# The second projection of a mixture-of-experts feed-forward, transposed and summed in PSUM

### What is the reference?

```python
def _swiglu(h):
    a, b = jnp.split(h, 2, axis=-1)
    return silu(a) * b
hs = jnp.einsum('bsd,ndf->nbsf', x, sw1) + sb1[:, None, None, :]
shared_out = jnp.einsum('nbsf,nfd->bsd', _swiglu(hs), sw2) + sb2.sum(0)
probs = softmax(x @ gate_w + gate_b, axis=-1)
topk_probs, topk_idx = top_k(probs, 2)
cw = jnp.sum(one_hot(topk_idx, 8) * topk_probs[..., None], axis=2)
hr = jnp.einsum('bsd,edf->ebsf', x, rw1) + rb1[:, None, None, :]
out_e = jnp.einsum('ebsf,efd->ebsd', _swiglu(hr), rw2) + rb2[:, None, None, :]
return shared_out + jnp.einsum('ebsd,bse->bsd', out_e, cw)
```

### What does the change do?

The order of experts becomes shared first (`ORD`). The second projection has the split weights w2h, w2l stationary and the gated rows moving, split in high (ScalarE) and low (VectorE) halves, as three f32r matmuls of 512 columns. The shares are multiplied into the gated rows on GpSimd before that; for this the transposed shares are written to DRAM and read back to all 128 partitions, two experts a DMA. All nine experts and the biases are summed in one PSUM bank; the sum is copied by ScalarE, transposed back by TensorE and added to x in one operation. TensorE now runs three experts' first projections ahead, and the next group's gate and rows are prepared earlier.

```diff
+            def shares_to_all(k, g, par):
+                sp_.wait_ge(s["f_ctc%d" % k], g + 1)
...
+                sp_.dma_start(cw_dram[par], cwT[0:NE].rearrange("e t p -> e (t p)")).then_inc(s["f_wr%d" % k], 16)
+                sp_.wait_ge(s["f_wr%d" % k], 16 * (g + 1))
+                for j in range(NE // CH):
+                    e = slice(j * CH, (j + 1) * CH)
+                    sp_.dma_start(cwB[:, par, e, :], cw_dram[par, e].unsqueeze(0).broadcast_to([P, CH, GT])
+                                  ).then_inc(broadcast_in(par, j * CH), 16)
...
+                def weigh(g, p, par, turn):            # GpSimd
...
+                    pool.wait_ge(s["f_g%d" % k], i + 1)
+                    pool.wait_ge(broadcast_in(par, e), 16 * (turn + 1 + k * NG // 2))
+                    reached(pool, s["f_lo%d" % k], i - 1)
+                    pool.tensor_tensor(gw[:, o, :], gf[:, o, :], cwB[:, par, e, :], ALU.mult).then_inc(s["f_w%d" % k], 1)
...
+                def high(g, p, par):                   # ScalarE
...
+                    act.activation(gh[:, o, :], gf[:, o, :] if p == 0 else gw[:, o, :],
+                                   ACT.Copy).then_inc(s["f_hi%d" % k], 1)
...
+                def output(g, p, par):                 # TensorE
...
+                        pe.matmul(PS[:, 4, :], b2[:], cwT[:].rearrange("e t p -> e (t p)"), start=True, stop=False)
+                    pe.wait_ge(s["f_lo%d" % k], g * NX + p + 1)
+                    mm3(pe, PS[:, 4, :], w2h[:, e, :], w2l[:, e, :], gh[:, o, :], gl[:, o, :],
+                        start=False, stop=(p == NX - 1)).then_inc(s["f_o%d" % k], 1)
+
+                def back(g):
...
                     for t in range(G4):
                         c = slice(t * P, (t + 1) * P)
-                        if e == NX - 1:
-
-                            pe.matmul(PS[:, 4 + o, c], cwT[:, t, :], b2[:], start=True, stop=False)
-                        m = pe.matmul(PS[:, 4 + o, c], gf[:, o, c], w2s[:, e, :], start=(e != NX - 1), stop=True)
-                    m.then_inc(s["f_o%d" % k], 1)
+                        m = pe.transpose(PS[:, 5, c], yTs[:, c], ident)
+                    m.then_inc(s["f_yb%d" % k], 1)
...
+                def low(g, p, par):                    # VectorE
...
+                    dve.wait_ge(s["f_hi%d" % k], i + 1)
+                    reached(dve, s["f_o%d" % k], i - 1)
+                    dve.tensor_tensor(gl[:, o, :], gf[:, o, :] if p == 0 else gw[:, o, :], fp(gh[:, o, :]),
+                                      ALU.subtract).then_inc(s["f_lo%d" % k], 1)
...
+                    for p in range(NX):                # VectorE's order within a group
+                        chain(1)
+                        if p + 1 < NX or n_after > 0:
+                            low(g, p, par)
+                        chain(2)
...
+                        if p == 2 and not first:
+                            add(g - 1)
+                        if p + 3 < NX or n_after > 0:
+                            multiply(g, p, par)
+                        chain(1)
```

More of the change, by code:

```diff
@@ L64, in hybrid_block_kernel @@
         half = sb("half", [P, T])
-        w2s = sb("w2s", [F, NX, D])
+        w2h = sb("w2h", [F, NX, D], f32r)
+        w2l = sb("w2l", [F, NX, D], f32r)
         w1h = sb("w1h", [P, NX, 2 * F], f32r)
@@ L133, in hybrid_block_kernel @@
         w1s = part(0, [NX, 2 * F])
+        w2s = part(0, [NX, D])
         at[:] = [0, 0]
@@ L173, in hybrid_block_kernel @@
         dec = sb("dec", [P, 2, 3, HT, H])
[L176 to L179, removed]
+        ORD = (NE,) + tuple(range(NE))
+        GT = G4 * P
         GN = 19
+        CH = 2
         at[:] = [0, 0]
@@ L185, in hybrid_block_kernel @@
         frs = sb("frs", [P, G4])
-        fxh = part(1, [2, G4 * P])
-        fxl = part(1, [2, G4 * P])
-        fxn = part(0, [G4, D])
-        fxf = part(0, [G4 * P])
-        wsum = part(0, [2, NA, G4 * P])
+        fxh = part(1, [2, GT])
+        fxl = part(1, [2, GT])
+        gh = kh[:].rearrange("p (o n) -> p o n", o=2)
+        gl = kl[:].rearrange("p (o n) -> p o n", o=2)
+        cwB = part(0, [2, NE, GT])
+        fxn = part(0, [G4, D])
+        fxf = part(0, [GT])
+        sil = part(0, [2, GT])
+        gf = part(0, [2, GT])
+        gw = part(0, [2, GT])
+        yTs = part(0, [GT])
         fnm = sb("fnm", [P, G4])
@@ L195, in hybrid_block_kernel @@
         cwT = sb("cwT", [NX, G4, P])
-        sil = part(0, [2, G4 * P])
-        gf = part(0, [2, G4 * P])
+        cw_dram = nc.dram_tensor("cw_rows", (2, NE, GT), f32).ap()
         PS = ctx.enter_context(nc.psum_tensor("PS", [P, 8, 512], f32))
@@ L209, in hybrid_block_kernel @@
             names += [n + str(k) for n in """f_bn f_ag f_ve f_rs f_nm f_xn f_tr f_xh f_xf f_xl f_gl f_lg f_th f_cw f_ct
-                f_ctc f_h f_s f_g f_o f_x f_xa f_as f_xw""".split()]
+                f_ctc f_h f_s f_g f_w f_hi f_lo f_o f_yc f_yb f_x f_wr""".split()]
+            names += ["f_c%s%d" % (n, k) for n in "abcd"]
         s = {n: sem(n) for n in names}
@@ L221, in reached, with broadcast_in, slot_ahead @@
                 eng.wait_ge(sm, value)
[L223 to L230, removed]
+        def broadcast_in(par, e):
+            return s["f_c%s%d" % ("abcd"[e // CH], par)]
+        def slot_ahead(g, p, par, d):
+            p += d
+            if p >= NX:
+                g, p, par = g + 1, p - NX, 1 - par
+            if p < 0:
+                g, p, par = g - 1, p + NX, 1 - par
+            return g, p, par, (par * NX + p) % 2
         def mm3(pe, dst, ah, al, bh, bl, start=True, stop=True):
@@ L250, in _, with store @@
                 sp_.wait_ge(s["ld_x"], 16 * (b + 1))
[L252 to L255, removed]
+            def shares_to_all(k, g, par):
+                sp_.wait_ge(s["f_ctc%d" % k], g + 1)
+                for j in range(NE // CH):
+                    reached(sp_, broadcast_in(par, j * CH), 16 * (k * NG // 2 + g // 2))
+                reached(sp_, s["f_w%d" % k], (g - 1) * NE)
+                sp_.dma_start(cw_dram[par], cwT[0:NE].rearrange("e t p -> e (t p)")).then_inc(s["f_wr%d" % k], 16)
+                sp_.wait_ge(s["f_wr%d" % k], 16 * (g + 1))
+                for j in range(NE // CH):
+                    e = slice(j * CH, (j + 1) * CH)
+                    sp_.dma_start(cwB[:, par, e, :], cw_dram[par, e].unsqueeze(0).broadcast_to([P, CH, GT])
+                                  ).then_inc(broadcast_in(par, j * CH), 16)
+            def store(g):
+                sp_.wait_ge(s["f_x1"], g + 1)
+                sp_.dma_start(o_dram[g * G4:(g + 1) * G4].rearrange("t p d -> p t d"),
+                              X[:, g * G4:(g + 1) * G4, :]).then_inc(s["o_done"], 16)
+            for g in range(NG):
+                shares_to_all(0, g, g % 2)
+            for g in range(NG):
+                shares_to_all(1, g, g % 2)
+                if g > 0:
+                    store(g - 1)
+            store(NG - 1)
             sp_.wait_ge(s["o_done"], 16 * NG)
@@ L302, in rows_lo, with group @@
                     pool.wait_ge(s["f_xf%d" % k], g + 1)
+                    reached(pool, s["f_h%d" % k], (g - 1) * NX)
                     pool.tensor_tensor(fxl[:, par, :], fxf, fp(fxh[:, par, :]), ALU.subtract).then_inc(s["f_xl%d" % k], 1)
[L305 to L320, removed]
+                def weigh(g, p, par, turn):
+                    if p + 2 >= NX and par == 1:
+                        turn = turn + 1
+                    g, p, par, o = slot_ahead(g, p, par, 2)
+                    if p == 0:
+                        return
+                    e, i = ORD[p], g * NX + p
+                    pool.wait_ge(s["f_g%d" % k], i + 1)
+                    pool.wait_ge(broadcast_in(par, e), 16 * (turn + 1 + k * NG // 2))
+                    reached(pool, s["f_lo%d" % k], i - 1)
+                    pool.tensor_tensor(gw[:, o, :], gf[:, o, :], cwB[:, par, e, :], ALU.mult).then_inc(s["f_w%d" % k], 1)
+                def group(g, par, n_after, turn):
+                    for p in range(NX):
+                        if p + 2 < NX or n_after > 0:
+                            weigh(g, p, par, turn)
+                        if p == 1 and n_after > 1:
+                            power(g + 2)
+                        if p == 6 and n_after > 1:
+                            rows_lo(g + 2, par)
                 power(0)
@@ L324, in experts @@
                 power(1)
-                group(0, 0, False, False)
-                group(1, 1, False, False)
+                rows_lo(1, 1)
+                weigh(0, -1, 0, 0)
+                group(0, 0, 2, 0)
+                group(1, 1, 2, 0)
                 with pool.Fori(1, NG // 2 - 1) as i:
[L328 to L331, removed]
+                    group(2 * i, 0, 2, i)
+                    group(2 * i + 1, 1, 2, i)
+                group(NG - 2, 0, 1, NG // 2 - 1)
+                group(NG - 1, 1, 0, NG // 2 - 1)
             experts(0)
@@ L498, in gate_t @@
```

(252 more changed lines are left out.)

10 lines of the change are left out of this document (6 added, 4 removed).

### Where does the old version spend its time?

How to read it: one execution, slowest core, us unless ns; L and a number is a source line. 1 busy time by engine, 2 the same in 40 slices (tenths; PEclk the granted TensorE clock), 3 DMA queues, 4 the chain that set the end, 5 groups by cost and what they waited for, 6 DMA issues and landing times.

```text
span 1744.4 us, 32875 instructions
## 1 busy us (share of the span) xinstructions
PE 1589.4 (91%) x9756; PEld 1374.9 (79%) x9756; DVE 1284.1 (74%) x3819; ACT 948.5 (54%) x2037; POOL 642.3 (37%) x634
## 2 busy tenths in 40 slices
PE   4999999799999999978788888788787999999998
PEld 3888888688888888867677777677676888888887
DVE  4677676567767767658888888888975677677675
ACT  2555555454555555545655655655654545555554
POOL 0210100123232222235766776676772232322222
PEclk9999999989999999977989888998998999999999
DMA  5000000000000000000000000000000000000000
GB/s 156 1 1 0 0 0 0 1 1 2 0 0 0 0 0 0 1 1 1 1 1 0 0 0 0 0 0 0 0 1 1 13 7 12 12 7 11 12 12 13
DMA packets 21441, 11.71 MB, mean 7 GB/s; under 512 B 1633, under 2 KB 21254, under 8 KB 21382
## 3 DMA queue, kind: packets, MB, share of 16 engines
q1 hardware_dynamic: 17340, 8.66, 1.7%
q10 hardware_dynamic: 4042, 2.33, 0.5%
HBM read 6.78 MB, written 4.19 MB: 6 GB/s over the span
## 4 chain that ended last, share of the span: by engine, by line
PE 73%; DVE 12%; issue 8%; ACT 5%; DVEq 1%; POOL 0%; DMA 0%; ACTq 0%; SPq 0%; POOLq 0%
PE PS L799 16%; PE PS L234 10%; PE PS L236 10%; PE PS L235 10%; PE PS L721 7%; PE PS L798 3%; DVE AF L1398 3%; PE PS L733 3%; PE PS L959 2%; PE PS L958 2%; PE PS L768 2%; ACT L621 1%; PE PS L945 1%; PE PS L761 1%; PE PS L697 1%
## 5 line engine op out<-in xcount | busy, mean ns | idle before, releaser
L506 ACT ACTIVATE AF<-PS,b1n 128x512 f32<-128x512 f32 x288 | 198.3, 688 | 367.8 <-PE PS L236 363.4
L1249 DVE SCALAR_TENSOR_TENSOR AF<-PS,b1n,AF 128x512 f32<-128x512 f32 x288 | 215.1, 747 | 228.8 <-ACT AF L506 225.8
L799 PEld LDWEIGHTS PS<-w2s,AF 128*128 128x128 f32 x2304 | 313.9, 196 | 44.5 <-DVE AF L1249 5.9
L799 PE MATMUL PS<-w2s,AF 128*128 128x128 f32 x2304 | 342.3, 286 | 1.2 <-DVE AF L1249 1.2
L310 POOL TENSOR_TENSOR AF<-AF 128x512 f32<-128x512 f32 x128 | 163.8, 1280 | 361.0 <-ACT AF L519 280.0
L234 PE MATMUL PS<-AR,w1h 128*128 128x512 f32 x576 | 259.6, 451 | 0.0
L236 PE MATMUL PS<-AR,w1l 128*128 128x512 f32 x576 | 235.9, 409 | 0.0
L235 PE MATMUL PS<-AR,w1h 128*128 128x512 f32 x576 | 233.8, 406 | 0.0
L1398 DVE SCALAR_TENSOR_TENSOR AF<-AF,cw 128x512 f32<-128x512 f32 x192 | 168.3, 877 | 17.2 <-ACT AF L583 16.1
L1259 DVE SCALAR_TENSOR_TENSOR X<-PS,cwt,X 128x128 f32 (+1 forms) x512 | 157.9, 340 | 0.0
L519 ACT ACTIVATE AF<-PS,cwt 128x128 f32<-128x128 f32 x512 | 145.5, 373 | 0.4 <-PE PS L799 0.4
(11 more groups left out here) (236 smaller groups left out, 3501.7 us busy)
## 6 DMA issues: line engine op xcount, KB each, us to landing
X<-in_L_attn_a_Q_dram SPq DMA_DIRECT2D x8, 512.0 KB, 3.8
out_dram<-X SPq DMA_DIRECT2D x16, 256.0 KB, 2.3
AF<-in_L_ffn_rw_dram ACTq DMA_DIRECT2D x1, 1024.0 KB
w2s<-in_L_ffn_rw_dram ACTq DMA_DIRECT2D x1, 512.0 KB
AF<-in_L_attn_b_W_in_dram ACTq DMA_DIRECT2D x1, 384.0 KB
mk<-in_masks_dram SPq DMA_DIRECT2D x1, 256.0 KB, 3.1
wos<-in_L_attn_b_W_out_dram ACTq DMA_DIRECT2D x1, 128.0 KB
AF<-in_L_ffn_sw_dram ACTq DMA_DIRECT2D x1, 128.0 KB
```

The source lines that it names most:

```text
L506: act.activation(sil[:, o, :], PS[:, 2 * o, :], ACT.Silu, bias=b1[:, e, 0:1]).then_inc(s["f_s%d" % k], 1)
L799: m = pe.matmul(PS[:, 4 + o, c], gf[:, o, c], w2s[:, e, :], start=(e != NX - 1), stop=True)
L1249: dve.scalar_tensor_tensor(gf[:, o, :], PS[:, 2 * o + 1, :], b1[:, e, 1:2], sil[:, o, :], ALU.add, ALU.mult).then_inc(s["f_g%d" % k], 1)
```

### What were the times without the change?

| | |
|---|---|
| time, median of three runs | 1743.99 us (1741.29 to 1746.32) |
| the profiled execution: span | 1744.4 us |
| TensorE busy | 1589.4 us, 91% |
| VectorE busy | 1284.1 us, 74% |
| ScalarE busy | 948.5 us, 54% |
| GpSimd busy | 642.3 us, 37% |
| TensorE busy, 400 to 650 us (first feed-forward) | 249.61 of 250 us, granted clock 0.97 |
| VectorE / ScalarE / GpSimd busy, same stretch | 178.35 / 136.53 / 71.39 us |
| TensorE busy, 700 to 1290 us (state-space layer) | 496.23 of 590 us, granted clock 0.89 |
| chain that ended last | TensorE 73%, VectorE 12%, issue 8%, ScalarE 5% |

### What was predicted before the run?

The prediction took the feed-forwards, bound by TensorE before, to be slowed by VectorE and GpSimd excluding each other: 27 us a group, 32 groups at 1.3 us more, 42 us, 1786 us. It predicted 1785 us, range 1675 to 1870.

### What happened to the run time?

Change in run time: +4.1%.

The changed kernel took 1811.43 us, against 1741.58 us for the kernel before (medians of five runs each): a ratio of 1.0406, with a 95% interval of 1.0382 to 1.043. The profiled execution had a span of 1818.0 us.

A forecast was written before the change was run, and what follows sets the result against it.

The forecast's parts named there:

- TensorE saves, and would need about 23 us a group instead of 25.6: Feed-forward stages: split matmuls replacing f32 output matmuls and a cheaper bias, less four added transposes, cut TensorE to about 23 us.
- A VectorE operation that starts during a GpSimd operation ends with it: Feed-forward stages: GpSimd's 1.29 us share multiplications and VectorE's 0.68 us subtractions for the low parts exclude each other.
- About half of the nine turns take 3.4 us and the others 2.4, so a group takes 27: Feed-forward group: turns with gate steps between multiplication and subtraction make 15 us, the others 11; with the final add 27.
- 32 groups at 1.3 us more make 42 us: Both feed-forward stages, 16 groups each: the longer groups add 42 us to the kernel, giving 1786 us.
- The broadcasts of the shares should not show: Feed-forward stages: the broadcasts of the shares run ahead and should add no visible time.
- The way to a faster kernel, 1660 us, if the subtractions mostly begin ahead of GpSimd: Feed-forward stages: GpSimd hides under the products, TensorE's 23 us a group hold, time 1660 us; chance of faster 0.35.

### Why the forecast of a slower kernel was right

The main cause is that GpSimd's multiplications by the shares and VectorE's operations with two operands in SBUF exclude each other. With the shares left out of the sum and GpSimd's multiplication, its result unused, cut to 4 columns, the kernel took 1668.23 us; with the same unused multiplication 512 columns wide it took 1814.21 us. Nothing but the width differs, and in the wide form VectorE's products waited for GpSimd's result only twice, 2.8 us in all. The 146 us between the two are twice the loss of the change, 1811.43 against 1741.58 us.

- **TensorE saves, and would need about 23 us a group instead of 25.6.** Right: with the narrow unused multiplication a group took 23.0 us. The three split matmuls of 512 columns took 0.69 us, forecast 0.70, and the bias 1.05 us, forecast 0.85. (The forecast's own terms add up to 23.5 us, not 23.)
- **A VectorE operation that starts during a GpSimd operation ends with it.** Right. Four gate steps a group (VectorE's small operations that compute the next group's shares) took 1.12 to 1.28 us instead of 0.19, and the subtractions for the low parts 0.87 instead of 0.69. "SBUF — State Buffer" of the Trainium skill, under "Who interferes with whom", says that a VectorE instruction with two SBUF inputs contends with a GpSimd instruction that reads SBUF, and that whichever comes second is blocked. The traces agree, with a gate step of 1.25 us and a GpSimd multiplication of 1.80 us. The same section of the Trainium skill says that a VectorE instruction with at most one SBUF input does not contend, outside certain fast modes. The product of the gated rows, which reads its hidden units from PSUM, agrees: it took its 0.75 us inside a GpSimd operation.
- **About half of the nine turns take 3.4 us and the others 2.4, so a group takes 27.** Right in the first part: five turns (from one product to the next) in a row took 16.1 us a group, forecast 15, with VectorE at work in 16.27 us of a stretch of 16.71, so there VectorE's turns did set the pace. In four of the five it was a gate step and not the subtraction that sat out the multiplication. The other four turns took 11.3 us, forecast 11, but 2.8 each in place of 2.4, and for that the forecast had no term: the held gate steps delayed the shares, and TensorE, in order, stood 2.8 us a group for them, then ran about 3 us at 1.2 GHz. So 27.4 us a group came near the forecast partly by luck. With the gate steps done in fewer turns TensorE's wait for the shares vanished and the kernel took 1768.11 us, 43 us less; but an estimated 37 us less time was held there too, so what TensorE's order costs by itself stays open.
- **32 groups at 1.3 us more make 42 us.** Mis-sized: the profiled executions differ by 57 us within the two feed-forwards, and by 74 in all. The profiled execution of the changed kernel was 8 us over the median of its five, so a part of the 74 is scatter. Of the other 17 us, 5 lie ahead of the first product, where two groups are now prepared instead of one, and 12 between the last product of the first feed-forward and the first of the second (574.8 us before, 586.5 after). The forecast had no term for either, and the cause of the 12 stays open: the run with the wide unused multiplication had 575.8 us there.
- **The broadcasts of the shares should not show.** Right as far as the waits tell: none in the list is for them.
- **The way to a faster kernel, 1660 us, if the subtractions mostly begin ahead of GpSimd.** They did not: 9 of 82 in the 250 us did, and 31 were lengthened. The price named for a kernel with nothing held was right within 10 us: 1668.23, in a kernel that leaves the shares out.

### What carries over to other kernels?

Work moved to an idle GpSimd isn't free while VectorE reads two operands from SBUF: count the time of both as exclusive, and look for short VectorE operations that end together with a GpSimd operation. Here the same multiplication on VectorE itself took 0.68 us instead of 1.35, and the kernel 1708.38 us instead of 1811.43, 1.9% less than the kernel before. An in-order engine turns one late small result into a wait of its own, so a chain of small steps belongs well ahead of the place where its end is asked for.

### What was not expected of the hardware?

Operations of 32 columns paid most: a gate step of 0.19 us became 1.25 us, while the 512-wide subtractions lost 0.19 us each on average, since 36 of 82 began only as the multiplication ended or later, often with a gate step having sat it out. And a pause of 2.8 us of TensorE cost more than itself: the granted clock was 0.50 for the next 3 us.

Two rows of the kernel before set bounds to the main cause. A VectorE operation on four columns with one operand in SBUF (`fve<-fmv`, begun at 506.60 us) took 1.07 us and ended within 0.03 us of GpSimd's sum, so two operands are not the only form that is held. And a GpSimd power of four columns, 1.02 us long from 507.75, did not lengthen two VectorE operations with both operands in SBUF inside it: they took 0.21 and 0.19 us.
